# Order of the projections, token layout, V's bias and the plan's factors in an attention and expert kernel

### What is the reference?

```python
Q = (query @ Wq.T + bq); K = (query @ Wk.T + bk); V = (query @ Wv.T + bv)   # each to heads
scores = einsum('bhqd,bhkd->bhqk', Q, K) / sqrt(dh)
x = conv_general_dilated(scores by query, conv_w, padding=[(1, 1)]) + conv_b  # heads are channels
out = einsum('bhqk,bhkd->bqhd', softmax(x), V).reshape(b, s, e) @ Wo.T + bo
...
pi = sinkhorn(-(xf @ gate_W.T))       # 20 x (rows, columns), epsilon 0.05
top_idx = top_k(pi, 2)
y = silu(xf @ W_gate[e].T) * (xf @ W_up[e].T) @ W_down[e].T
out = sum over the two chosen experts of y * pi
...
x = x + layernorm(attention(layernorm(x)))
x = x + layernorm(ffn(layernorm(x)))
```

### Which lines change?

- The prologue makes K, then Q, then V. x's four chunks have a semaphore each; the small loads are split over three semaphores. The four transposed chunks and the projections get PSUM banks of their own.
- Q is copied twice by ScalarE (f16 `q_hi` and f32 `q32`), with a strided read; GpSimd subtracts them into `q_lo`, which VectorE did.
- The matmuls that added bv to V are gone; GpSimd adds bv in the attention stage, after the pairs of head 1.
- Tokens: a partition holds 16 consecutive tokens (2 KB of a chunk of four in one run) in place of tokens 32 apart (512 bytes in a run), on load and on store; the last store of a chunk is one issue, not four.
- The reciprocals of the plan's row and column sums are written to PSUM and read from there.

```diff
-            for c in range(NC):
-                sp.dma_start(x[c * VW:(c + 1) * VW, :, :],
-                             query[0, c * BANK:(c + 1) * BANK, :].rearrange("(t r) d -> r t d", r=VW)).then_inc(x_in, 16)
+            tokens = query[0].rearrange("(p t) d -> p t d", t=NT)
+            for c in range(NC):
+                ts = slice(c * TPC, (c + 1) * TPC)
+                sp.dma_start(x[:, ts, :], tokens[:, ts, :]).then_inc(x_in[c], 16)
...
+            pool.wait_ge(rows_in, 16 * 2)
+            for c in range(NC):
+                cols = slice(c * BANK, (c + 1) * BANK)
+                pool.wait_ge(q_ready, 2 * (c + 1))
+                nc.gpsimd.tensor_tensor(q_lo[:, cols], q32[:, cols], q_hi[:, cols], ALU.subtract).then_inc(q_lo_ready, 1)
...
-                nc.scalar.activation(hT[:, :].rearrange("e (a t r) -> e t a r", a=NC, r=VW)[:, c * TPC:(c + 1) * TPC, :, :],
-                                     bank[2 + c % 2][:, :].rearrange("e (t a r) -> e t a r", a=NC, r=VW), ACT.Copy).then_inc(hT_ready, 1)
+                nc.scalar.activation(hT_tiles[:, c * TPC:(c + 1) * TPC, :], hT_bank[c][:, :].rearrange("e (t p) -> e t p", p=P),
+                                     ACT.Copy).then_inc(hT_ready, 1)
...
+                for dst in (q_hi, q32):
+                    nc.scalar.activation(dst[:, c * BANK:(c + 1) * BANK].rearrange("e (t r) -> e t r", r=VW),
+                                         q_bank[c][:, :].rearrange("e (r t) -> e t r", r=VW), ACT.Identity,
+                                         bias=bq_col[:, :]).then_inc(q_ready, 1)
...
-            for c in range(NC):
-                cols = slice(c * BANK, (c + 1) * BANK)
-                dve.wait_ge(q_hi_ready, c + 1)
-                nc.vector.scalar_tensor_tensor(q_lo[:, cols], bank[4 + c][:, :], bq_col[:, :], q_hi[:, cols],
-                                               ALU.add, ALU.subtract).then_inc(q_lo_ready, 1)
...
-                nc.tensor.matmul(bank[4 + c][:, :], wT[:, 0, :], hT[:, c * BANK:(c + 1) * BANK], start=True, stop=True).then_inc(q_done, 1)
-            for c in range(NC):
-                nc.tensor.matmul(bank[c][:, :], wT[:, 1, :], hT[:, c * BANK:(c + 1) * BANK], start=True, stop=True).then_inc(k_done, 1)
...
-                    nc.tensor.matmul(dst, hT[:, t * P:(t + 1) * P], wT[:, 2, :], start=True, stop=False)
-
-                    last = nc.tensor.matmul(dst, onesf[0:1, :], bv_row[0:1, :], start=False, stop=True)
+                nc.tensor.matmul(k_bank[c][:, :], wT[:, 1, :], hT[:, c * BANK:(c + 1) * BANK], start=True, stop=True).then_inc(k_done, 1)
+            for c in range(NC):
+                nc.tensor.matmul(q_bank[c][:, :], wT[:, 0, :], hT[:, c * BANK:(c + 1) * BANK], start=True, stop=True).then_inc(q_done, 1)
+            for c in range(NC):
+                pe.wait_ge(k_ready, c + 1)
                 for j in range(TPC):
...
+                    last = nc.tensor.matmul(v_bank[c][:, j * E:(j + 1) * E], hT[:, t * P:(t + 1) * P], wT[:, 2, :], start=True, stop=True)
...
+            def first_values():
+
+                nc.gpsimd.tensor_tensor(V[:, :, :], V[:, :, :], attn["bv_row"][:, None, :].broadcast_to([P, NT, E]),
+                                        ALU.add).then_inc(first_values_ready, 1)
+                pool.wait_ge(first_values_ready, 1)
+                nc.gpsimd.tensor_copy(vpad[:, 0, :, 0:DH], V[:, :, 0:DH]).then_inc(first_values_ready, 1)
...
+                elif m == 0:
+                    pe.wait_ge(first_values_ready, 2)
...
+    row_factor, col_factor = bank[5][:, NT * NX:NT * (NX + 1)], bank[5][:, NT * (NX + 1):NT * (NX + 1) + NX]
...
-                for a in range(NC):
-                    sp.dma_start(rows[a][:, ts, :], x[a * VW:(a + 1) * VW, ts, :]).then_inc(out_in, 16)
+                sp.dma_start(tokens[:, ts, :], x[:, ts, :]).then_inc(out_in, 16)
...
-                link(nc.vector.reciprocal(row2[:, :], row[:, :]))
-                nc.vector.scalar_tensor_tensor(plan[:, :, :], row2[:, :, None].broadcast_to([P, NT, NX]), PLAN, plan[:, :, :],
+                link(nc.vector.reciprocal(row_factor, row[:, :]))
+                nc.vector.scalar_tensor_tensor(plan[:, :, :], row_factor[:, :, None].broadcast_to([P, NT, NX]), PLAN, plan[:, :, :],
...
-                link(nc.vector.reciprocal(cmax[:, :], col[:, :]))
-                link(nc.vector.tensor_tensor(plan[:, :, :], plan[:, :, :], cmax[:, None, :].broadcast_to([P, NT, NX]), ALU.mult))
+                link(nc.vector.reciprocal(col_factor, col[:, :]))
+                link(nc.vector.tensor_tensor(plan[:, :, :], plan[:, :, :], col_factor[:, None, :].broadcast_to([P, NT, NX]), ALU.mult))
```

More of the change, by code:

```diff
@@ L135, in build @@
                 V=sb("V", [P, NT, E]),
+                bv_row=sb("bv_row", [P, E]),
                 taps_all=sb("taps_all", [P, H, KS]), cb_all=sb("cb_all", [P, 2, H]),
@@ L163, in prologue @@
     gate_raw = sb("gate_raw", [NX, E])
-    bq_col, bk_col, bv_row = sb("bq_col", [P, 1]), sb("bk_col", [P, 1]), sb("bv_row", [P, E])
+    bq_col, bk_col = sb("bq_col", [P, 1]), sb("bk_col", [P, 1])
     st, mean = sb("st", [P, NT, 6]), sb("mean", [P, NT])
@@ L169, in prologue @@
     hT = sb("hT", [P, S])
-    acc = attn["kc_scratch"][:, 0:S]
+    acc, q32 = attn["kc_scratch"][:, 0:S], attn["kc_scratch"][:, S:2 * S]
     bank = [ps(f"bank{i}", [P, BANK]) for i in range(8)]
-    x_in, w_in, small_in = sem("x_in"), sem("w_in"), sem("small_in")
+    x_in, w_in, bias_in, taps_in, rows_in = [sem(f"x_in{c}") for c in range(NC)], sem("w_in"), sem("bias_in"), sem("taps_in"), sem("rows_in")
     const_step, dve_step, act_step = sem("const_step"), sem("dve_step"), sem("act_step")
@@ L178, in prologue @@
     hT_done, hT_ready = sem("hT_done"), sem("hT_ready")
-    q_done, q_hi_ready, q_lo_ready = sem("q_done"), sem("q_hi_ready"), sem("q_lo_ready")
+    q_done, q_ready, q_lo_ready = sem("q_done"), sem("q_ready"), sem("q_lo_ready")
     k_done, k_ready, v_done, v_ready = sem("k_done"), sem("k_ready"), sem("v_done"), sem("v_ready")
-    SMALL = 5 + DH + 1
+    hT_tiles = hT[:, :].rearrange("e (p t) -> e t p", t=NT)
+    hT_bank, k_bank, q_bank, v_bank = (tuple(bank[i] for i in ids) for ids in ((2, 3, 4, 5), (6, 7, 0, 1), (2, 3, 4, 5), (6, 7, 0, 1)))
     with nc.Block() as block:
@@ L191, in _ @@
             sp.dma_start(gate_raw[:, :], gate_W).then_inc(w_in, 16)
[L192 to L196, removed]
+            sp.dma_start(bq_col[:, :], bq.rearrange("(p a) -> p a", a=1)).then_inc(bias_in, 16)
+            sp.dma_start(bk_col[:, :], bk.rearrange("(p a) -> p a", a=1)).then_inc(bias_in, 16)
             for d in range(DH):
                 sp.dma_start(taps_all[d:d + DH * (H - 1) + 1:DH, :, :],
-                              conv_w.rearrange("o i t -> i o t")).then_inc(small_in, 16)
-            sp.dma_start(cb[:, 0, 0:1], conv_b[0:1].partition_broadcast(P)).then_inc(small_in, 16)
+                              conv_w.rearrange("o i t -> i o t")).then_inc(taps_in, 16)
+            sp.dma_start(cb[:, 0, 0:1], conv_b[0:1].partition_broadcast(P)).then_inc(taps_in, 16)
+            sp.dma_start(cb_all[:, 0, :], conv_b.partition_broadcast(P)).then_inc(taps_in, 16)
+            sp.dma_start(attn["bv_row"][:, :], bv.partition_broadcast(P)).then_inc(rows_in, 16)
+            sp.dma_start(keep["bo_row"][:, :], bo.partition_broadcast(P)).then_inc(rows_in, 16)
         @block.gpsimd
@@ L230, in _ @@
                 act.wait_ge(hT_done, c + 1)
-                nc.scalar.activation(hT[:, :].rearrange("e (a t r) -> e t a r", a=NC, r=VW)[:, c * TPC:(c + 1) * TPC, :, :],
-                                     bank[2 + c % 2][:, :].rearrange("e (t a r) -> e t a r", a=NC, r=VW), ACT.Copy).then_inc(hT_ready, 1)
-            act.wait_ge(small_in, 16 * SMALL)
+                nc.scalar.activation(hT_tiles[:, c * TPC:(c + 1) * TPC, :], hT_bank[c][:, :].rearrange("e (t p) -> e t p", p=P),
+                                     ACT.Copy).then_inc(hT_ready, 1)
+            act.wait_ge(bias_in, 16 * 2)
+            for c in range(NC):
+                act.wait_ge(k_done, c + 1)
+                nc.scalar.activation(kT[:, 1 + c * BANK:1 + (c + 1) * BANK], k_bank[c][:, :], ACT.Identity,
+                                     bias=bk_col[:, :]).then_inc(k_ready, 1)
             for c in range(NC):
                 act.wait_ge(q_done, c + 1)
-                nc.scalar.activation(q_hi[:, c * BANK:(c + 1) * BANK], bank[4 + c][:, :], ACT.Identity,
-                                     bias=bq_col[:, :]).then_inc(q_hi_ready, 1)
-            for c in range(NC):
-                act.wait_ge(k_done, c + 1)
-                nc.scalar.activation(kT[:, 1 + c * BANK:1 + (c + 1) * BANK], bank[c][:, :], ACT.Identity,
-                                     bias=bk_col[:, :]).then_inc(k_ready, 1)
+                for dst in (q_hi, q32):
+                    nc.scalar.activation(dst[:, c * BANK:(c + 1) * BANK].rearrange("e (t r) -> e t r", r=VW),
```

(51 more changed lines are left out.)

### What does the profiler show before the change?

How to read it: one execution, slowest core, us unless ns; L and a number is a source line. 1 busy time by engine, 2 the same in 40 slices (tenths; PEclk the granted TensorE clock), 3 DMA queues, 4 the chain that set the end, 5 groups by cost and what they waited for, 6 DMA issues and landing times. The chain is left out here.

```text
span 1560.1 us, 24027 instructions
## 1 busy us (share of the span) xinstructions
PE 1474.7 (95%) x8797; PEld 665.7 (43%) x8797; DVE 1214.7 (78%) x2213; ACT 1046.0 (67%) x1198; POOL 554.2 (36%) x333
## 2 busy tenths in 40 slices
PE   6798999999999999999999999999999578899997
PEld 4333333333334343333433333434345255566655
DVE  5577888888888888888888888888878778855464
ACT  2676677777777777777777777777767544455564
POOL 0750615234260606153342606061000024455654
PEclk9799999999999999999999999999999879999999
DMA  2000100001000000000110000100212000000000
GB/s 38 0 4 7 11 8 7 8 8 11 8 8 8 8 10 9 8 7 8 8 11 8 8 7 8 11 8 8 61 35 82 1 1 1 2 8 1 7 7 7
DMA packets 28598, 18.08 MB, mean 12 GB/s; under 512 B 12872, under 2 KB 25424, under 8 KB 28496
## 3 DMA queue, kind: packets, MB, share of 16 engines
q1 hardware_dynamic: 28496, 16.76, 7.8%
HBM read 15.64 MB, written 1.11 MB: 11 GB/s over the span
## 5 line engine op out<-in xcount | busy, mean ns | idle before, releaser
L626 DVE TENSOR_TENSOR probs<-score_pv_ps,shift 128x512 f32<-128x512 f32 x1024 | 666.1, 686 | 198.3 <-PE score_pv_ps L493 194.2
L588 ACT ACTIVATE probs<-probs,cb 128x1024 f32<-128x1024 f32 x512 | 587.4, 1147 | 196.5 <-DVE probs L626 192.9
L491 PE MATMUL score_pv_ps<-q_hi,kc_hi 128*128 128x512 f16 x1024 | 390.3, 381 | 7.1 <-ACT shift L559 4.2
L492 PE MATMUL score_pv_ps<-q_lo,kc_hi 128*128 128x512 f16 x1024 | 388.9, 380 | 0.0
L493 PE MATMUL score_pv_ps<-q_hi,kc_lo 128*128 128x512 f16 x1024 | 388.6, 380 | 0.0
L554 ACT ACTIVATE dif_abs<-max_ps 128x1024 f32<-128x1024 f32 x248 | 251.9, 1016 | 119.4 <-PE max_ps L449 117.8
L613 DVE CUSTOM_DVE_ANT_0 dif_abs<-max_ps,dif_abs 128x1024 f32<-128x1024 f32 x248 | 300.9, 1213 | 0.5 <-ACT dif_abs L554 0.5
L503 PE MATMUL score_pv_ps<-probs,vpad 128*32 128x512 f32 x2048 | 246.2, 598 | 2.0 <-ACT probs L588 2.0
L434 POOL COPY cb<-cb_all 128x2 f32<-128x2 f32 x15 | 2.8, 187 | 628.9 <-ACT probs L588 628.8
L491 PEld LDWEIGHTS score_pv_ps<-q_hi,kc_hi 128*128 128x128 f16 x1024 | 99.7, 97 | 233.6 <-DVE probs L626 139.3
L746 POOL TENSOR_TENSOR a_lo<-a,a_hi 128x512 f16<-128x512 f32 x128 | 148.4, 1165 | 133.1 <-ACT a_hi L809 126.1
(11 more groups left out here) (194 smaller groups left out, 1454.4 us busy)
## 6 DMA issues: line engine op xcount, KB each, us to landing
shift<-shift_rows SPq DMA_DIRECT2D x60, 128.0 KB, 3.9
kc_scratch<-L_ffn_W_down SPq DMA_DIRECT2D x2, 1024.0 KB, 5.4
x<-L_attn_query SPq DMA_DIRECT2D x4, 256.0 KB, 4.7
out<-x SPq DMA_DIRECT2D x16, 64.0 KB, 1.7
shift_rows<-negmax SPq DMA_DIRECT2D x60, 1.0 KB, 2.8
taps_all<-L_attn_conv_w SPq DMA_DIRECT2D x8, 3.0 KB, 2.4
w_raw<-L_attn_Wq SPq DMA_DIRECT2D x1, 64.0 KB
w_raw<-L_attn_Wk SPq DMA_DIRECT2D x1, 64.0 KB
```

The costliest lines, as they stand in the source:

```text
L491: nc.tensor.matmul(dst, kc_hi[:, par, ks], q_hi[:, qs], start=True, stop=False)
L492: nc.tensor.matmul(dst, kc_hi[:, par, ks], q_lo[:, qs], start=False, stop=False)
L588: nc.scalar.activation(two, two, ACT.Exp, bias=cb[:, par, 0:1], scale=1.0 / SQD).then_inc(exp_done, 1)
L626: nc.vector.tensor_tensor(probs[:, (h * NT + kt) % PRING, c, :], score_bank(h, s), shift[:, par, c, :], ALU.add).then_inc(sub_done, 1)
```

### How fast was the old version?

| what | us |
|---|---|
| median of 3 runs (lowest, highest) | 1568.62 (1567.84, 1569.09) |
| the profiled execution, its own time / span | 1561.92 / 1560.1 |
| busy PE / DVE / ACT / POOL | 1474.7 / 1214.7 / 1046.0 / 554.2 |
| first statistics of x (L262) start | 8.34 |
| Q's matmuls (L310) start / K's (L312) / V's (L319) | 19.24 / 22.75 / 26.18 |
| taps of head 0 (L285 to L290) start / end | 27.19 / 35.64 |
| last copy of V (L244) ends / attention's first matmul | 45.66 / 45.96 |
| first score matmul (L491) | 72.72 |
| first plan iteration (L921) starts / last (L930) ends | 1269.43 / 1330.40 |
| last four output stores issued: start / length | 1556.60 / 1.77 |

### Did it help?

Run time went down by 1.6%.

The changed kernel took 1543.01 us (1541.18 to 1543.60, 4 runs) beside 1568.23 us before (1564.63 to 1569.09, 4 runs): a ratio of 0.9842, interval 0.9824 to 0.9859, or 22 to 28 us less. In the later comparisons the kernel before had medians of 1564.24 and 1564.74 us (1561.59 to 1567.82, 15 runs); against those the gain is 21.5 us. The profiled executions are 1561.92 and 1542.89 us, 19.0 apart, and their spans 1560.1 and 1541.0.

A forecast was written before the change was run, and what follows sets the result against it. The prediction took two stretches to matter, the first stage up to V's last copy at 45.66 us and DVE's plan iterations; 13.2 - 2 + 7 + 0.8 = 19 us off 1568.6 gives 1549.6 us, most likely 1542 to 1557.

The forecast's parts named there:

- both mechanisms: The two stretches said to matter: the first stage, gain 13.2 us, and DVE's iterations of the plan, gain 7 us.
- The load of x: First stage: a semaphore per chunk and 2 KB runs replace DVE's wait until 8.34 us for all of x; 2.5 us less.
- V without its bias: First stage: without the bias matmuls, V takes 16 x 0.41 = 6.6 us at full clock.
- The end of the first stage: V's last copy at 31.0 us, DVE's pairs at 29.5; taken as 32.5 for sharing with GpSimd's subtractions, gain 13.2 us.
- making K first: First stage: K projected first brings DVE's taps forward by one projection, 3.5 us.
- The clock's fall moving into the row maxima: After the first stage: the drop of clock may move into the row maxima that follow, giving 2 us back.
- The plan: First pass of the experts: PSUM factors keep two DVE products at 0.29 us, 9.2 us less work, 7 counted as gain.
- The last store: End of the kernel: the output's last four stores become one, 0.8 us less.
- The sum: Whole kernel: 13.2 - 2 + 7 + 0.8 = 19 us off 1568.6, so 1549.6 us.

### Why was the prediction right, and where it was off?

The forecast was 1549.6 us, 19 us less, from a range of 1542 to 1557; measured were 1543.0 and 25.2 us less beside the kernel before's 1568.2, 21.5 beside the 1564.5 of its later runs. The direction and both mechanisms held.

**Main cause.** Two parts carry most of the gain. V's bias as matmuls: alone on the kernel before, taking them out gained 9.8 us (8.1 to 13.3); put back into the changed kernel they cost 11.5 us. The plan's factors in PSUM: put back to SBUF in the changed kernel they cost 9.6 us, and alone they gained 5.5 us (4.4 to 9.7). In the profiles before and after 9.9 of the 19.1 us had been gained at the plan's first row and 8.7 arose in the plan. The token layout may be a third: with the old one three of four executions were 5.5 to 5.9 us slower than the changed kernel and one 0.5. The order K before Q gave nothing measurable: 1543.1 us with Q first. The costs of putting a part back are to a time from other rounds and uncertain by some 4 us.

**The load of x**, put at 2.5 us: the normalised tokens start at 10.12 us instead of 13.89, 3.8 us. Statistics now start on the first chunk at 4.26 instead of waiting for all four until 8.34, and the last chunk was in by 6.92 at the latest. How much the longer runs and the separate waits each give was not separated. The projections start only 3.2 us earlier (16.06 for 19.24): the copies of hT, now strided, take 1.04 us each for 0.60, which the sum had at nothing.

**V without its bias**, put at 16 x 0.41 = 6.6 us at full clock: this is the step that failed, by size. It took 3.73 us. The forecast read 0.41 us between a pair of V and a pair of bias as the price of each, and took away half. But beside a bias matmul V's own matmuls were also slow: their 32 instructions by themselves take 0.117 us each, not 0.21. And beside bias matmuls V ran on at the low clock: in all three traced kernels with them the clock fell during V (at 31.9 us before) and stayed low to V's end, 13.1 to 13.9 us in which TensorE was never idle; in all five without them V was over at 26.7 to 31.5 us, and the clock fell only then, while TensorE waited for the next stage. It fell between 30.0 and 36.1 us in all eight, so that the bias matmuls brought the fall about is not shown; that they kept the clock from coming back is likely, as the matmuls of the row maxima had it back within 5.8 us of their start in all eight. V fell from 18.8 to 3.7 us, of which the stage could use only a part, since other engines then set its end.

**The end of the first stage**, put at 32.5 us with 31.0 for V and a margin for DVE and GpSimd: it was 32.6 us, and attention began 13.0 us earlier, as against 13.2 forecast. That agreement is partly luck: V was in at 27.4, but GpSimd's four subtractions took 10.56 us in place of 4.6 and ended the stage. They and DVE's taps both read two SBUF operands, and each waits for the other; with Q first, which sets them apart, they were back at 1.16 us each. That is why making K first, put at 3.5 us, gave nothing: with Q first the stage ended 1.3 us later, in an execution that lost 1.6 us to a slow first projection.

**The clock's fall moving into the row maxima**, put at 2 us back: from attention's first matmul to the first plan row the profile lost 3.15 us, 1.3 in the maxima (5.7 us at 1.2 GHz, where there were 2.9 before), 1.2 in head 0, 1.1 in the rest of the heads, less 0.5 behind them. The forecast took this loss as fixed, but it grows with the gain. Attention began at 32.96 us in the changed kernel, at 34.24 with Q first, at 35.77 with the plan's factors in SBUF and at 36.33 with the old token layout; the clock came back at 38.7 to 39.6 in all four, and the plan's first row began at 1259.58, 1259.75, 1259.51 and 1259.62. So in these executions the last 3.4 us of the 13.0 had left nothing by then. The earlier attention began, the longer its first matmuls were at the low clock (5.7, 5.3, 3.2 and 2.6 us), and in the changed kernel's profile the clock fell once more near 1213 us, where it did not in the other three.

**The plan**, put at 7 of 9.2 us: the two products fell by 9.2 us (20.2 to 11.0), less 0.3 for the reciprocals into PSUM, and the stretch by 8.66. Hardly any of it turned into waits, since VectorE set the pace there. The Trainium skill, SBUF — State Buffer, section Who interferes with whom, says that "a DVE instruction with two SBUF inputs contends with a GpSimd instruction that reads SBUF"; the traces agree, with 557 ns against 288 for the same product beside the same GpSimd work, and 291 to 294 ns in the kernel before for those products that ran beside GpSimd for less than 0.1 us.

**The last store**, put at 0.8 us: 3.50 to 2.83, 0.7.

**The sum.** The terms of the two profiles add up to 19.1 us, where 19 was forecast, with misses that cancel: the plan gave 1.7 more, the stretch between took 1.2 more. The timed difference is 21.5 to 25.2. One profile is one execution: the kernel before ran between 1561.6 and 1569.1 us, and its profile (1561.92) is among the fastest, while the changed kernel kept within 1541.2 to 1543.6. In the profiles the first projection alone differed by up to 3 us between kernels that have the same instructions there; what else makes the spread is open.

### What carries over to other kernels?

A bias added by a one-row matmul is not as cheap as its row: it slowed its neighbours, V ran on at the low clock beside it, and it was worth 10 us here for 16 tiles; add it where an engine has slack. Where VectorE sets the pace beside GpSimd, look for its instructions whose mean is above that of the same shape elsewhere, and move one operand to PSUM. Before work is moved to GpSimd, see what VectorE reads in that stretch: the order K first was made worthless by four subtractions put beside it. And before a stage is shortened, see when the clock comes back in the one behind it: here 3 us of a shorter first stage were gone by the plan's first row.

### What did the runs show of the hardware?

Alternating with matmuls of one row (1x128), 128x128 f32 matmuls took nearly twice as long per instruction as by themselves: a pair every 0.41 us at full clock beside 3.73 us / 32 = 0.117 us each.

The engine was busy by the profile all through that alternation (26.2 to 45.0 us, without a gap), and the granted clock still fell from 2.4 to 1.2 GHz in it, at 31.9, and stayed there. A busy row is no promise of the clock.

The first projection, eight f32 instructions on 512 columns, took 3.67 us in the profiles before and after and with the old token layout, 5.26 with V's bias alone changed, 5.57 with the plan alone, 5.24 with Q first, 5.55 with V's bias back and 6.64 with the plan back in SBUF; the second projection took 3.60 each time. In the five long ones the early steps from one instruction to the next are 0.85 us, two to four of them in full, and the later ones 0.43, as all but the first are in the short ones. That is twice the step, as at 1.2 in place of 2.4 GHz. The granted clock reads 1.00 there in all of them, so that the column did not show it. The Trainium skill, TensorE: Matmul & The Clock Gate, section Part 1: The HAM clock gate, says that the low clock is the default, that activity lifts it, and that the point of transition varies from run to run. The steps agree with that: long ones first, then short ones, and a point of change that moved by up to 3 us between executions, each of a kernel of its own. It bounds what one profile can say of a gain of a few us.
